# Other orders of all engines, and other places of spare matmuls, in the first and last rounds of a four-stage pipeline

### Which function is being tuned?

```python
x = _layernorm(x + _L0_gnn_ref(x, adj, ...), axis=-1)   # 4 attention heads, a second attention, an FFN, a layer norm
x = _layernorm(x + _L1_gnn_ref(x, adj, ...), axis=-1)   # 8 heads of dot-product attention
x = _layernorm(x + _L2_gnn_ref(x, adj, ...), axis=-1)   # message passing with degrees
x = _layernorm(x + _L3_gnn_ref(x, adj, ...), axis=-1)   # one attention head of width 128, beside its values
```

### Which lines change?

Ten of the fifteen order strings are replaced, those of HEAD and TAIL on all five engines. Each keeps its number of letters of every stage; only TensorE's number of spare entries changes, from 42 to 34 in HEAD and from 31 to 54 in TAIL. ORDER and all pieces of work stay as they are.

Read by pieces (A0.2 is the third piece of stage A of the first group), some places differ in this way. TensorE had sixteen spare entries between A0.1 (logits) and A0.2 (the transposes of the probabilities), and now has none there. In the drain, D2.3 (the message product of the last group but one) and D2.4 (the transposes behind its norm) had C2.4, C2.5 and nothing else near them; now thirteen spare entries stand between them. VectorE subtracts the rounded head weights (its third S) behind the first two pieces of A, not ahead of them, and ScalarE rounds them ahead of its first piece of A. SyncE loads the first rows ahead of the weights of the second attention.

```diff
 HEAD = {
-    "pe": "SFFFFFFFFFAFAFFFFFFFFFFFFFFFFAAFFFAFFAAAAAAAAFABBABBAFFFBBBFAAFBBBAFXAAAAAABAAFBBBBAABCACCCBCCBAAFXABBCBACABACACCXAAAAFCXFA",
-    "dve": "SSSAAASAASAAASAAAAAAABAABAABABBBABBSAAAAAAAABASABABABBBBABBCBBBABXASBACBCCAABCCCACBAXABBBABBACXAXBAABAABCCCAC",
-    "act": "ASAAAAASAASASAAXAAAAAAAAXAASAXBBBABBABAABAAAAABAABAAAAAAABBABBAXBCBABCSCCAABAAAABCAAABBCCACBACCAAABAAACA",
-    "pool": "SAAAAAXAAABBABXBAAAABAAABCBCBAAAAAXCX",
-    "sp": "SSXSXSXSXXABXBAXCAX",
+    "pe": "SFFFFFFFFFXAFFAAFAFFAFFFAAAAAAAXABAFFFBBBAFBFABBFAFABBBXAFAABAAAAFAABFACBBBFFFBCABCCBCCAFACBBXABFFAACCAAAABCCAACFA",
+    "dve": "SSAXAXXSASAAAASAASAAAAAAAABSBABABABBBABBAXABAAABABABABABBAABABSCBBABBSAABACBBCCCAACCCAAAABAABBABABCABAABCCCBACBB",
+    "act": "SXAAAAAAAAASAASAAAAAAAAASSBBBAABABABAABAAABAAAXBAAABASAAABAABBBACBBCACCABAABAACAAACBAABCCACAAACBAAACXXAB",
+    "pool": "SAXAAAAAXABABABBAAAAABABCXABCBAAXAACA",
+    "sp": "ASSXXASXSSXXBBAXCXX",
 }
 ...
 TAIL = {
-    "pe": "BABBDCBACBCDDDBCBACADCBDABBACAABAADACCAACCDBCDFBBCDBCBDCDCBDCCBFDCDFBBBDFFFCCBCDCDFCFFFFCFFFDCCCDCCDDDDFCCCDFCCFFCDDFFDFDADDFFFFFDDFDFFFFDD",
-    "dve": "DCABBABDDBABDDBDBDCAACCCABACCACABBABADADABBDDCADBABCDCDCBDCDCDBBBDBDBDDDCDCBBCCCCCBDDDDBBBDCBBBDCBCBCDDCCDDDCCDDDCDCDCCACDCDDDCDCDCDCDDDDDDDDDDDDDDDDDD",
-    "act": "DBACBBABCDBAACCBADDAABDDAACAABBAABADAACCCDCACABACDBCDBBBBDCCCDBDBDCDBBCADDCCCCBBCCDCDCCDDCCDDDCCDCCDCDDDDDDDDDD",
-    "pool": "ABACBDBBCAAADABBACCBDCBDCCCDDCDD",
-    "sp": "CBDBCCDDAD",
+    "pe": "BABBDBDBADDCBCCABCDACCCDABDBBAAAABAACCCAACDBCDBBCBDCCCBDDDCBCBFDBDBBFCDFCFBCFFCCFDFFFDCFFFFCFFFDCCCDDCDCFFFFFFCFFFFFFFDFFDCCFCCDCDDAFFFFDFDDDFFFFFFDFDFDFFFFFDFDFF",
+    "dve": "DDDDBCBABBABADDDBABACCCCAACBCACDADBABABDBDAAABDCABCCBDCBDCDCDDBBDBDBDDBDCCBBDCCCCCBDDBDBBDBDBCDBDBCDCBCDCCDDDDCCCCDDCDCCCDDDDCDCDCDCDDADDDDDDDDDDDDDDDD",
+    "act": "BDABBBDACBACCDBAACDAADABADCCABABDAAADCCBAACACAABCCDBBBCDCBCDBDBBDCDDBBDCCDCBCCBDCCDCCCDCCDDDCCDCCDDCDDDDDDADDDD",
+    "pool": "ABCABBDDBCAAAABCCBBDDCBCCCDDACDD",
+    "sp": "BCBACDCDDD",
 }
```

More of the change, by code:

```diff
@@ L37 @@
 HEAD = {
-    "pe": "SFFFFFFFFFAFAFFFFFFFFFFFFFFFFAAFFFAFFAAAAAAAAFABBABBAFFFBBBFAAFBBBAFXAAAAAABAAFBBBBAABCACCCBCCBAAFXABBCBACABACACCXAAAAFCXFA",
-    "dve": "SSSAAASAASAAASAAAAAAABAABABBBABBSAAAAAAAABASABABABBBBABBCBBBABXASBACBCCAABCCCACBAXABBBABBACXAXBAABAABCCCAC",
-    "act": "ASAAAASAASASAAXAAAAAAAAXAASAXBBBABBABAABAAAAABAABAAAAAAABBABBAXBCBABCSCCAABAAAABCAAABBCCACBACCAAABAAACA",
-    "pool": "SAAAAAXAAABBABXBAAAABAAABCBCBAAAAAXCX",
-    "sp": "SSXSXSXSXXABXBAXCAX",
+    "pe": "SFFFFFFFFFXAFFAAFAFFAFFFAAAAAAAXABAFFFBBBAFBFABBFAFABBBXAFAABAAAAFAAABFACBBBFFFBCABCCBCCAFACBBXABFFAACCAAAABCCAACFA",
+    "dve": "SSAXAXXSASAAAASAASAAAAAAABSBABABBABBAXABAAABABABABABBAABABSCBBABBSAABACBBCCCAACCCAAAABAABBABCABAABCCCBACBB",
+    "act": "SXAAAAAAAASAASAAAAAAAAASSBBBAABABABAABAAABAAAXBAAABASAAABAABBBACBBCACCABAABAACAAACBAABCCACAAACBAAACXXAB",
+    "pool": "SAXAAAAAXABABABBAAAAABABCXABCBAAXAACA",
+    "sp": "ASSXXASXSSXXBBAXCXX",
 }
```

### What does the profiler show before the change?

How to read it: one execution, slowest core, us unless ns; L and a number is a source line. 1 busy time by engine, 2 the same in 40 slices (tenths; PEclk the granted TensorE clock), 3 DMA queues, 4 the chain that set the end, 5 groups by cost and what they waited for, 6 DMA issues and landing times. The chain is left out here.

```text
span 1361.3 us, 39402 instructions
## 1 busy us (share of the span) xinstructions
PE 1268.1 (93%) x13786; PEld 1170.9 (86%) x13786; DVE 1115.4 (82%) x2781; ACT 882.2 (65%) x2695; POOL 558.6 (41%) x507
## 2 busy tenths in 40 slices
PE   7887999999999999999999999999999999998876
PEld 5676889999898999998989999999899999998764
DVE  6357788888988888889888888898888888986764
ACT  3445766766677667766776767667767676676532
POOL 3223444444434444444344444443444444433320
PEclk9899999999999999999999999999999999999989
DMA  7111111111111111110111111111111111010000
GB/s 191 32 31 29 29 42 37 32 32 41 29 40 42 42 35 34 31 42 27 42 42 42 34 35 31 42 27 42 42 42 31 38 31 42 27 43 20 21 13 16
DMA packets 58767, 51.99 MB, mean 38 GB/s; under 512 B 4625, under 2 KB 58449, under 8 KB 58737
## 3 DMA queue, kind: packets, MB, share of 16 engines
q1 hardware_dynamic: 58242, 50.88, 13.1%
q0 software_dynamic: 496, 0.73, 0.3%
HBM read 39.01 MB, written 8.39 MB: 35 GB/s over the span
## 5 line engine op out<-in xcount | busy, mean ns | idle before, releaser
L541 POOL TENSOR_TENSOR heads_lo<-work,heads_hi 128x512 fp32r<-128x512 f32 x128 | 169.3, 1333 | 193.8 <-ACT heads_hi L686 193.4
L897 DVE TENSOR_SCALAR work<-work 128x256 f32<-128x256 f32 x256 | 167.8, 706 | 4.7 <-ACT work L694 2.7
L1139 PE MATMUL psum<-share,w_heads_hi 128*128 128x256 f32 x512 | 157.7, 308 | 6.7 <-DVE share L945 4.2
L1139 PE MATMUL psum<-w_out_hi,heads_hi 128*128 128x258 f32 x512 | 150.3, 294 | 3.7 <-POOL heads_lo L541 3.7
L1140 PE MATMUL psum<-w_out_lo,heads_hi 128*128 128x258 f32 x512 | 145.1, 283 | 0.0
L1141 PE MATMUL psum<-w_out_hi,heads_lo 128*128 128x258 f32 x512 | 144.5, 282 | 0.0
L1140 PE MATMUL psum<-share,w_heads_hi 128*128 128x256 f32 x512 | 144.5, 282 | 0.0
L1141 PE MATMUL psum<-share,w_heads_lo 128*128 128x256 f32 x512 | 144.5, 282 | 0.0
L677 ACT ACTIVATE work<-psum 128x512 f32<-128x512 f32 x128 | 76.0, 594 | 73.4 <-PE psum L1141 73.4
L883 DVE BATCH_NORM_STATS2 work<-work 128x6 f32<-128x256 f32 x320 | 119.1, 414 | 3.2
L692 ACT ACTIVATE work<-work,eps 128x2 f32<-128x2 f32 x160 | 46.5, 291 | 98.9 <-DVE work L888 98.9
(11 more groups left out here) (211 smaller groups left out, 4547.8 us busy)
## 6 DMA issues: line engine op xcount, KB each, us to landing
work<-x_dram SPq DMA_DIRECT2D x64, 256.0 KB, 2.8
work<-xT_dram SPq DMA_DIRECT2D x32, 256.0 KB, 2.7
x_swapped<-x_dram SPq DMA_DIRECT2D x64, 128.0 KB, 3.0
out_dram<-work SPq DMA_DIRECT2D x32, 256.0 KB, 2.2
qkv<-qkv SPq DMA_DIRECT2D x64, 64.0 KB, 2.1
work<-w_heads_dram SPq DMA_DIRECT2D x4, 256.0 KB, 4.0
qkv<-w_out_dram SPq DMA_DIRECT2D x1, 1024.0 KB, 8.6
work<-w_dram SPq DMA_DIRECT2D x2, 256.0 KB, 5.0
```

Source lines behind the costliest of these rows:

```text
L541: po.tensor_tensor(ht[1][:, C * h:C * h + C, :], hf[h % 2], ht[0][:, C * h:C * h + C, :].bitcast(F32), ALU.subtract).then_inc(ht_lo, 1)
L897: add[t](ve.tensor_scalar(dst[:, t, :], src[:, t, :], mv[:, t, 0:1], rs[:, t, 0:1], ALU.subtract, ALU.mult))
L1139: te.matmul(out, lhs[0], rhs[0], start=start, stop=False)
```

### How long did it take before?

| | before |
|---|---|
| time, median of 3 | 1361.58 us (1360.19 to 1361.78) |
| profiled execution: its time, its span | 1363.11 us, 1361.3 us |
| TensorE busy over the span | 1268.1 us, 93% |
| VectorE, ScalarE, GpSimd busy | 82%, 65%, 41% |
| granted TensorE clock, 30 to 40 us | 0.67 |
| granted TensorE clock, 60 to 70 us | 0.54 |
| granted TensorE clock, 1170 to 1320 us | 1.00 |
| granted TensorE clock, 1320 to 1330 us | 0.66 |
| TensorE busy, 0 to 170 us | 141.74 us |
| TensorE busy, 1160 to 1361 us | 168.59 us |

### What was expected?

TensorE was taken to bound the untouched loop, and chains between engines, with TensorE partly at its lower clock, the fill and drain. Sum: 1361.6 - 2 + 1 - 0.5 - 2.2 + 1 - 2 = 1356.9 us; predicted 1357, range 1349 to 1365.

### Faster or slower?

New time over old: 1.0022, so close to no change.

The changed kernel took 1364.34 us (median of 12 runs, 1362.28 to 1365.85), against 1361.58 us before (12 runs, 1359.46 to 1364.88). The ratio is 1.0022, with a 95% interval of 1.0013 to 1.0030: slower by 0.2%, about 3 us. The forecast was 1357 us.

The account below looks back on a forecast made before the run.

Parts of the forecast that it names:

- The other reorderings of the drain, with fewer blocked queues: Drain: the remaining order changes, with fewer blocked queues, were put at 2 us gained.
- those two steps: Drain, last round but one: transposes behind the normalization and eight last-layer products, giving back 0.45 and 1.0 us at full clock.
- 1 us for the thirteen spare entries: Drain: the entries last 6.4 us, 2 us more than the wait they fill, unless they start earlier; 1 us charged.
- forecast 1.5 us gained: Fill: 2 us gained by moving the rounding, 1 us charged for the clock, 0.5 us gained by earlier loads and fewer entries.
- The 2 us for moving the rounding: Fill: rounding of the head weights and its subtraction leave the first softmax chain; 2 us counted as gained.
- The 1 us charged for the bare wait: Fill: without the sixteen spare entries before the first transposes, TensorE may fall to the lower clock earlier; 1 us charged.
- The spare entries behind TensorE's last product cost nothing: End of the drain: the last spare entries lie behind TensorE's last product and were claimed to cost nothing.

### Why was the prediction wrong?

The main cause of the measured outcome: the first 45 us of the drain, in which the new orders of the engines leave TensorE waiting longer, and slower behind its longest wait. The same 46 pieces of TensorE's work, counted from the last group's node scores (its first products in stage A), took 47.87 us instead of 44.14. With the new fill and the whole old drain the kernel ran at 0.9986 of the kernel before (0.9974 to 0.9998); with the new second part of the drain but the old first part on every engine at 0.9979 (0.9957 to 1.0000); the changed kernel at 1.0022 (1.0013 to 1.0030). The 3.73 us are made up, by the traces, of 1.56 us more waits (7.47 against 5.91 us) and 1.62 us for 24 products at the lower clock (4.62 against 3.00 us); the remaining 0.55 us I can't assign.

The steps of the prediction, one by one:

- The failed step, and the one that turned the sign: "The other reorderings of the drain, with fewer blocked queues, I put at 2 us gained". No row stood behind this term. It was -2 us in the sum. It measured +3.7 us in the first part of the drain, and about +2 us more on the way from there to the transposes behind the message-passing norm of the last group but one (at 1322.19 us before, at 1325.04 us after). In the first part the new orders pull the message products of group 28 ahead of group 29's first transposes for the dot-product attention, on TensorE, VectorE and ScalarE. On TensorE the two projections behind those transposes start 14.7 us after the last group's node scores, before at 7.4 us. In the old drain they fill the time in which the last group's softmax and the second attention's softmax go round the other engines; in the new one TensorE waits 3.26 us there. That link from the order to the wait is read from the timelines; that order alone was not put back in a run.
- Which single order pays for it is not settled. Four mends were aimed at the waits that the traces showed. On TensorE alone they moved the wait from one piece to the next (3.26 us for VectorE, then 3.25 us for GpSimd, then 2.51 us for ScalarE) and the first part became longer, 49.4 and 49.2 us. With ScalarE's eviction of K put ahead of the exponentials no wait was over 1.54 us and the first part still took 48.5 us. With group 30's ELU moved forward on VectorE too it took 46.9 us, at the full clock; its waits were still 8.04 us, more than in the changed kernel, so the 0.94 us that it is shorter are the clock's. Only the old order of all engines gave 44.1 us (45.6 us with the new second part, and 1.25 us of that was a drop of the clock).
- "At the full clock those two steps [...] would give back [...] 2.2 us", less 1 us for the thirteen spare entries. In the traces the gain was there. The transposes took 0.60 us and the products of the last layer 1.09 us, for 1.11 and 2.10 before. From the start of these transposes to the end it is 36.9 us in five traces with the new second part, against 39.1 to 39.3 us in three with the old one. With the thirteen entries taken out it was 40.19 us, against 38.46 us in the changed kernel, both with a drop of the clock at 1340 us; so about 1.7 us of this gain are the thirteen entries'. The entries held the transposes back by 0.3 us at most, not by 1 us. The total hides this gain because the same transposes start 56.5 to 57.5 us behind the 46th piece with the new orders, against 54.1 to 54.7 us with the old ones, and 56.49 us even without the thirteen entries. On VectorE five passes for the last group's attention, before two, stand ahead of the last step of the norm that they wait for, and this step starts 5.60 us behind the last addition before the norm, with the old orders 2.95 us; this order alone was not put back in a run. In the profiled execution two drops of the clock came on top, over 12 FFN products at 1290 us (2.83 us, before 1.68) and 24 message products at 1340 us (4.64 us, before 3.10), and left 38.46 us to the end.
- The fill: forecast 1.5 us gained, 2.9 us measured as medians with the new fill alone (1359.82 against 1362.69 us), 3.3 us in the trace of the changed kernel. The direction was right and the mechanism wrong. The 2 us for moving the rounding did not come: it took 1.91 us on ScalarE and had lain in that engine's wait for TensorE, and the first transposes start at 27.36 us, before at 27.28. The 1 us charged for the bare wait did not show in the changed kernel's trace, where the first head products start at 37.61 us (before 38.44). But in the six other traces with the same fill whose first transposes start as early (27.3 to 27.5 us), they start at 38.4 to 39.0 us, 0.8 us or more later than that: the charge was near what most executions pay. The gain came at 60 to 70 us, where the granted clock was 0.58 and 0.50 before and 0.66 and 1.00 after: the transposes of the second attention's result start at 66.29 us, before at 69.79, and at 67.06 us with the new fill alone. Which of the fill's five orders brings this was not separated. That the fill gained as forecast at all is luck: its gain came by another way than the one argued.
- The spare entries behind TensorE's last product cost nothing: from the start of the last product to the end it is 1363.5 - 1357.22 = 6.3 us, before 1361.3 - 1355.02 = 6.3 us.

Each queue is served in order. In the changed kernel the ELU of group 30 stood ready on VectorE behind another subtraction that waited 2.51 us for ScalarE, and started 25.0 us behind the node scores, 19.6 us before. The Trainium skill's page "Perfetto Trace Analysis", section "Tensor Engine Instruction (MATMUL, LD_WEIGHTS)", says "ACT/DVE/GPSIMD are strict FIFO". By that rule a ready piece never passes a waiting one, and the trace agrees. The same section says that the profiler computes TensorE's end times rather than observing them; so the lengths that carry the verdict here (fill, loop, first part) are taken from the start of one instruction to the start of another.

### What carries over to other kernels?

Where several engines run fixed queues, an order on one engine is only as good as its partners: mending the longest wait of one engine moved it to another engine twice, and no mend brought back more of the 3.7 us than the clock's share. Judge a reorder from a point at which the same set of pieces is done in both orders, and from the sum of waits up to it, not from the longest wait. A term for "other reorderings" with no row behind it is a guess whose sign is open; it should widen the range and not shift the forecast. A total that stands still can hide a gain: the spare matmuls did shorten the stretch behind them, and another order ahead of them took as much away. And one trace of a kernel does not show what the clock does in the next execution.

### What did the runs show of the hardware?

The clock fell behind short waits, and not in every execution. In the changed kernel it was at its lower level behind a wait of 1.31 us at 1340 us; the kernel before had the same 1.31 us wait at the same piece and a granted clock of 1.00 behind it:

```profile
1339.64 0.39 PE L1139 MATMUL psum<-w_msg_hi,xt 128*128 128x256 f32 x1 [1.31 <-DVE xt L1029]
```

Behind a wait of 2.05 us at the same piece, and with the same orders up to there, 12 products took 2.83 us in the changed kernel and 1.68 us in the kernel without the thirteen spare entries. With the old first part and the new second part 12 products at 1262 us ran at the lower clock behind a wait of 1.23 us; with the same pieces and a wait of 1.25 us and the old second part they took 1.68 us. The twelve executions of the changed kernel fall into two kinds, with mean clocks of 0.990 and of 0.986 to 0.987, and the first are about 2 us shorter.
